# Deformable convolution on eight cores: tap weights in 32x32 tiles, two sample buffers, rows requested ahead, and the horizontal weight on ScalarE

## The chip, the cores and the metric

The kernel runs on the eight cores of one Trainium2 chip, two dies of four cores. Each core computes one half of the output channels of one of four images. The metric is the device time of one execution, in microseconds (us), on the slowest core.

## The reference

A first layer (an attention on the last 32x32 patch, stopped by a statistical test) changes one patch of x. The second layer is a bottleneck with a deformable convolution, and it is here that the change lies:

```
y   = relu(group_norm(conv1x1(x, w1)))              # 128 -> 32 channels
off = conv3x3(y, w_off)                             # 18 channels: dy, dx of 9 taps
v   = bilinear sample of y at (row + ky + dy, column + kx + dx), for 9 taps
z   = sum over the 9 taps of w_def[tap] @ v[tap]     # 32 -> 32 channels
out = relu(group_norm(conv1x1(y + z, w3)) + x)      # 32 -> 128 channels
```

Where all offsets stay within one pixel, a sample is a sum over 3x3 neighbours with weights that are products of a vertical and a horizontal triangle, max(0, 1 - distance).

## The kernel before

Phase 1 loads x and computes the first layer, y and its group norm. Phase 2 is the deformable convolution and the end of the layer. Phase 3 is a fallback for large offsets, not executed here. Phase 4 ends it.

Phase 2 works on eight **chunks** of 16 image rows. A chunk has 9 taps, called **slots** (s = 9 t + k, 72 in all). Three slots (one ky, three kx) make a **set** u; each set is sampled in two **steps** (n = 2 u and 2 u + 1, 48 in all), so a chunk is six steps. The 128 image columns lie in four strips on the four groups of 32 partitions; the 512 columns of a tile are a "main" part of 448 and a "rest" of 64.

For a slot the work passes through four engines:

- TensorE, `offsets(s)`: one bf16 matmul of 128x512 puts the horizontal distance into the bank `ps_d` and one the vertical distance into the bank `ps_y`.
- ScalarE, `distance(s)` and `fall(s)`: `away` = |ps_d|, then `ydown` = ps_y and `ady` = |ps_y|. Each has two buffers.
- VectorE, `triangle(s)`: `hat` = min(away, 1) - 1, the negative horizontal weight. GpSimd makes `hatp` = -hat.
- VectorE, `weigh(s, a)` for three vertical neighbours a writes products into `planes`.
- TensorE, `sample(n)`: fp32 matmuls in 32x32 tiles, four partition groups by two blocks at a time. The two blocks of a step go to different groups of output partitions. Even steps take blocks 0 and 1 (15 row groups), odd steps blocks 2 and 3 (13). They fill `ps_v`.
- ScalarE, `keep(n)`: two activations copy `ps_v` to `vs`, which has one buffer.
- TensorE, `add_taps(n)`: six fp32 matmuls with 128x128 block-diagonal weights `wbd` (two records each, so 12) add the taps of the step into the bank `ps_sum`.

Two further kinds of work share the bank `ps_side`, three uses per chunk: `("conv", 0)`, the offset convolution of a later chunk (TensorE `fill`, ScalarE `drain` into `x36`), and `("h", 0)`, `("h", 1)`, the last 1x1 convolution of an earlier chunk (one matmul; six small drains). GpSimd cuts `x36` into three bf16 parts and SyncE's queue copies them into `pxd` and `pyd`, the operands of `offsets`.

Every engine has its own fixed order of instructions. TensorE's in step n is: `offsets` of the first slot of the step, `add_taps(n - 2)`, the uses that are due, `offsets` of the second slot (even steps alone have one), `sample(n)`. ScalarE's is: first slot, `keep(n - 1)`, drains, second slot. The offsets of a slot are made about five steps ahead of the last of its uses. A wait stands wherever a buffer must be free: `ps_y` of slot s waits until `ady` of slot s - 1 is made (`y_ready`), `ydown` of slot s waits for the planes of slot s - 2.

Of the kernel before, what the change touches and what calls it, by code (L numbers as in the profile page):

```python
# [29 lines left out]
IC = C // 4  # L30
# [4 lines left out]
K = 3  # L35
# [35 lines left out]
TURN = (0, 1, 0, 1)  # L71
# [3 lines left out]
CONV_STEP = lambda t: max(0, 2 * K * (t - 1) - 2)  # L75
H_STEP = 2 * K + 2
# [3 lines left out]
ADD_AT = TAPS + 5  # L80
# [52 lines left out]
def phase1(nc, a, patch, xdp, xst, gn, h_all, first, last):  # L133
# [6 lines left out]
    with ExitStack() as ctx:  # L140
# [64 lines left out]
        wbd, sel2, w36, pxd, pyd, shifted, xw = first  # L205
# [60 lines left out]
        with nc.Block() as block:  # L266
# [29 lines left out]
            def _(pool):  # L296
# [24 lines left out]
                for dst, src in ((fixed, a["fixed"]), (sel32, a["sel"]), (w36[:, :, :], a["w36"]), (wbd[:, :, :, :], a["wbd"])):  # L321
                    pool.dma_start(dst, src).then_inc(first_loaded, 16)
# [410 lines left out]
def phase2(nc, patch, xdp, xst, gn, h_all, hstat, flag, xres, xres_ready, xown, out, out_stored, first, last):  # L733
# [6 lines left out]
    with ExitStack() as ctx:  # L740
        sb = lambda n, s, d=F32: ctx.enter_context(nc.sbuf_tensor(n, s, d))
        sem = lambda n: ctx.enter_context(nc.semaphore(n))
        wbd, sel2, w36, pxd, pyd, shifted, xw = first
# [8 lines left out]
        hatp = sb("hatp", [C, 2, BANK])  # L752
# [15 lines left out]
        (shifted_made, shifted_done, first_made, first_cleared, turned, shifted_loaded, xd_step, xd_made, xd_stored,  # L768
         side_filled, side_drained, cut_step, px_loaded, d_filled, y_filled, away_ready, y_ready, hat_ready, hatp_ready,
# [3 lines left out]
            "side_filled side_drained cut_step px_loaded d_filled y_filled away_ready y_ready2 hat_ready2 hatp_ready "  # L773
# [11 lines left out]
        V_AT = np.cumsum([0] + [K * width for width in WIDTHS]).tolist()  # L785
        SUM_AT = np.cumsum([0] + WIDTHS).tolist()

        def uses(n):

            found = [(("conv", 0), t) for t in range(1, CHUNKS) if n == CONV_STEP(t)]  # L790
            for b in range(2):
                if (n - H_STEP - b) % (2 * K) == 0 and n >= H_STEP + b:
                    found += [(("h", b), (n - H_STEP - b) // (2 * K))]
            return found

        FIRST_USES = [(("conv", 0), 0)]
        LAST_USES = [use for n in range(STEPS, STEPS + 2 * K) for use in uses(n) if use[0][0] == "h" and use[1] <= LAST]
# [20 lines left out]
        with nc.Block() as block:  # L818

            @block.sync  # L820
            def _(sp):
# [62 lines left out]
            def _(pool):  # L884
# [11 lines left out]
                def positive(s):  # L896
# [4 lines left out]
                    in_turn(nc.gpsimd.tensor_scalar(hatp[:, s % 2, :], hat[:, s % 2, :], -1.0, 1.0, ALU.mult, ALU.mult), hatp_ready, s + 1)  # L901
# [16 lines left out]
                for s in range(SLOTS):  # L918
                    t, k = divmod(s, TAPS)
                    positive(s)  # L920
# [11 lines left out]
            def _(act):  # L932
                def drain(use):
# [7 lines left out]
                    else:  # L941
                        for m in range(2):
                            q, half = 2 * n + m, slice(OWN * m, OWN * m + OWN)
                            source = ps_side[half, 0:MAIN].rearrange("p (r x) -> p r x", x=STRIDE)
                            for ph in range(2):
# [4 lines left out]
                                                        ps_side[half, MAIN:].rearrange("p (r x) -> p r x", x=EDGE), ACT.Copy)  # L950
# [13 lines left out]
                def keep(n):  # L964
                    act.wait_ge(v_filled, n + 1)
                    at_least(act, taps_added, n - 1)
                    for g in PAIRS[n % 2]:
                        done = nc.scalar.activation(vs[:, V_AT[g]:V_AT[g + 1]], ps_v[:, g, 0:K * WIDTHS[g]], ACT.Copy)  # L968
# [19 lines left out]
                for s in range(AHEAD):  # L988
                    distance(s)
                    fall(s)  # L990
                for n in range(STEPS):
                    for m, s in enumerate(taps_at(n)):
# [3 lines left out]
                        fall(s)  # L996
                    if n:
# [3 lines left out]
                    for s in taps_at(n)[1:]:  # L1001
                        distance(s)
                        fall(s)
                keep(STEPS - 1)
# [10 lines left out]
            def _(pe):  # L1015
                def fill(use):
                    (kind, n), t = use
                    at_least(pe, side_drained, NUMBER[use] - 1)
                    bank = ps_side
# [19 lines left out]
                def offsets(s):  # L1039
# [4 lines left out]
                    at_least(pe, y_ready, s)  # L1044
# [554 lines left out]
```

## Time and profile before

| | us |
|---|---|
| median of three runs | 494.2 |
| lowest and highest | 493.69 and 497.04 |
| the profiled execution, its own time | 493.11 |
| span of its slowest core (5) | 491.2 |
| spans of the eight cores | 480.3 to 491.2 |

The profiled execution has one trace for each core; the rows below are of core 5, the slowest, where nothing else is said. A time in a row is counted from the start of the span. PE is TensorE's matmul part, PEld its weight loads, DVE VectorE, ACT ScalarE, POOL GpSimd, SP SyncE with its queue. L1081 is a line of the kernel; an fp32 matmul has two records.

### The profile page before, as it was taken

What the parts mean: (1) busy time and instruction counts of PE and PEld (TensorE: products, weight loads), DVE (VectorE), ACT (ScalarE), POOL (GpSimd) and SP (SyncE); (2) the same over time, 40 slices, a digit from 0 to 9 for tenths busy, and PEclk for the clock granted to TensorE, in tenths of its full rate; (3) what the DMA queues carried; (4) which work ended last, traced back from release to release, by engine and by line L of the source; (5) the groups of instructions that cost most, each with busy time, mean ns of one, the idle gap of its engine ahead of it and who ended that gap; (6) DMA issues with size and microseconds to landing.
All of it is one profiled execution on the core that took longest, in us unless ns stands there. A gap on an engine that the chain in (4) does not pass through costs nothing.

```text
span 491.2 us, 18600 instructions; the slowest of 8 cores (480.3 to 491.2 us)
## 1 busy us (share of the span) xinstructions
PE 392.0 (80%) x8232; PEld 252.1 (51%) x8232; DVE 318.4 (65%) x588; ACT 230.1 (47%) x506; POOL 120.3 (24%) x128
## 2 busy tenths in 40 slices
PE   0766999797756328999999999999999999999300
PEld 0222434343322103678678777687787777778100
DVE  0225656464475728969879788798797887871281
ACT  1301313022201335556766856768668568573281
POOL 5000000501200013526234253272452532420000
PEclk9997978678575655899999999999999999999655
DMA  8999979999700482181711704406218021000056
GB/s 213 309 313 308 285 228 319 333 276 279 217 0 1 88 194 30 40 176 28 134 38 29 156 3 94 91 12 127 50 23 162 3 66 25 3 4 5 0 142 203
DMA packets 60917, 61.48 MB, mean 125 GB/s; under 512 B 34032, under 2 KB 49456, under 8 KB 60320
## 3 DMA queue, kind: packets, MB, share of 16 engines
q1 hardware_dynamic: 59792, 56.97, 44.6%
q0 software_dynamic: 464, 2.79, 1.7%
q8 instruction: 66, 1.08, 0.9%
q10 hardware_dynamic: 576, 0.48, 0.4%
q14 instruction: 19, 0.16, 0.1%
HBM read 51.33 MB, written 6.46 MB: 118 GB/s over the span
## 4 chain that ended last, share of the span: by engine, by line
PE 47%; DVE 5%; ACT 5%; issue 3%; SPq 3%; POOL 1%; DMA 1%; POOLq 0%; DVEq 0%; ACTq 0%
PE ps_v L1081 20%; PE ps_sum L1055 14%; PE ps_d L1043 3%; PE ps_side L1036 3%; PE ps_side L1027 3%; PE ps_y L1045 3%; DVE h_all L1217 2%; SPq L849 2%; ACT h_all L947 2%; SPq L855 1%; ACT away L956 1%; ACT ady L962 1%; ACT ydown L961 1%; DVE xres L1163 0%; DMA pxd<-cuts 0%
## 5 line engine op out<-in xcount | busy, mean ns | idle before, releaser
L1081 PE MATMUL ps_v<-planes,xT 32*32 32x252 f32 (+5 forms) x5376 | 125.5, 305 | 1.2 <-issue 1.2
L1081 PEld LDWEIGHTS ps_v<-planes,xT 32*32 32x32 f32 x5376 | 97.4, 105 | 36.2 <-issue 15.8
L901 POOL TENSOR_SCALAR hatp<-hat 128x512 f32<-128x512 f32 x72 | 67.3, 935 | 196.9 <-DVE hat L1117 190.5
L1055 PEld LDWEIGHTS ps_sum<-vs,wbd 128*128 128x128 f32 x576 | 78.7, 192 | 6.9 <-issue 1.1
L1055 PE MATMUL ps_sum<-vs,wbd 128*128 128x140 f32 (+2 forms) x576 | 78.8, 287 | 0.7 <-issue 0.7
L956 ACT ACTIVATE away<-ps_d 128x512 f32<-128x512 f32 x72 | 43.5, 604 | 70.9 <-PE ps_d L1043 70.7
L1117 DVE TENSOR_SCALAR hat<-away 128x512 f32<-128x512 f32 x72 | 41.5, 576 | 50.7 <-ACT away L956 50.7
L1133 DVE SCALAR_TENSOR_TENSOR planes<-ydown,hat 128x512 f32<-128x512 f32 x72 | 65.6, 911 | 0.8 <-ACT ady L962 0.6
L1127 DVE SCALAR_TENSOR_TENSOR planes<-ady,hat 128x512 f32<-128x512 f32 x72 | 55.3, 768 | 0.0
L1125 DVE SCALAR_TENSOR_TENSOR planes<-ydown,hatp 128x512 f32<-128x512 f32 x72 | 49.5, 688 | 0.0
L407 PE MATMUL ps_y<-xr,w_in 128*32 128x480 f32 x256 | 45.3, 742 | 3.6 <-issue 2.2
L968 ACT ACTIVATE vs<-ps_v 128x504 f32<-128x504 f32 (+1 forms) x96 | 42.9, 516 | 7.1 <-PE ps_v L1081 7.1
L961 ACT ACTIVATE ydown<-ps_y 128x512 f32<-128x512 f32 x72 | 43.0, 598 | 4.1 <-DVE planes L1125 3.5
L962 ACT ACTIVATE ady<-ps_y 128x512 f32<-128x512 f32 x72 | 43.7, 607 | 0.0
L1043 PE MATMUL ps_d<-pxd,sel 128*128 128x512 bf16 x72 | 29.2, 405 | 12.9 <-DMA pxd<-cuts 11.8
L531 DVE BATCH_NORM_STATS2 y2stat<-ps_y 128x6 f32<-128x480 f32 x32 | 21.1, 660 | 24.8 <-PE ps_y L407 24.6
L1045 PE MATMUL ps_y<-pyd,sel 128*128 128x512 bf16 x72 | 28.9, 401 | 3.9 <-ACT ady L962 3.8
L426 PE MATMUL ps_k<-patch,proj 128*32 128x512 f32 x32 | 18.2, 701 | 15.8 <-DMA others<-in_patches 15.8
L342 ACT ACTIVATE xres<-ps_y 128x256 f32<-128x256 f32 x16 | 6.2, 386 | 48.7 <-PE ps_y L416 48.7
L947 ACT ACTIVATE h_all<-ps_side 64x224 f32<-64x224 f32 x64 | 22.5, 352 | 13.6 <-PE ps_side L1036 13.1
L1027 PE MATMUL ps_side<-shifted,w 96*32 96x448 f32 x192 | 25.0, 616 | 3.1 <-ACT shifted L976 3.1
L319 POOL COPY shifted<-xres 32x2286 f32<-32x2286 f32 (+1 forms) x3 | 6.3, 2086 | 83.0 <-ACT xres L342 82.9
(216 smaller groups left out, 443.9 us busy)
## 6 DMA issues: line engine op xcount, KB each, us to landing
xr<-in_x SPq DMA_DIRECT2D x16, 1920.0 KB, 14.3
shifted<-xd_padded SPq DMA_DIRECT2D x21, 320.0 KB, 4.9
xres<-in_xown SPq DMA_DIRECT2D x16, 256.0 KB, 4.2
out<-h_all SPq DMA_DIRECT2D x14, 256.0 KB, 4.2
xw<-xd_padded SPq DMA_DIRECT2D x28, 80.0 KB, 3.5
xd_padded<-xres SPq DMA_DIRECT2D x4, 520.0 KB, 7.3
others<-in_patches SPq DMA_DIRECT2D x1, 1536.0 KB, 14.0
h_all<-in_sel POOLq DMA_DIRECT2D x1, 1152.0 KB, 5.9
```

What stands on the lines that cost most here:

```text
L407: mm = nc.tensor.matmul(ps_y2[IMG[b], h, 0:UNIT], wf, xr[:, j, b, h * UNIT:(h + 1) * UNIT], start=True, stop=True)
L901: in_turn(nc.gpsimd.tensor_scalar(hatp[:, s % 2, :], hat[:, s % 2, :], -1.0, 1.0, ALU.mult, ALU.mult), hatp_ready, s + 1)
L956: nc.scalar.activation(away[:, s % 2, :], ps_d[:, :], ACT.Abs).then_inc(away_ready, 1)
L961: nc.scalar.activation(ydown[:, s % 2, :], ps_y[:, :], ACT.Copy)
L962: nc.scalar.activation(ady[:, s % 2, :], ps_y[:, :], ACT.Abs).then_inc(y_ready, 1)
L1043: nc.tensor.matmul(ps_d[:, :], sel2[:, 0, k, :], pxd[:, t % 2, :], start=True, stop=True).then_inc(d_filled, 1)
L1045: nc.tensor.matmul(ps_y[:, :], sel2[:, 1, k, :], pyd[:, t % 2, :], start=True, stop=True).then_inc(y_filled, 1)
L1055: mm = nc.tensor.matmul(ps_sum[:, SUM_AT[g]:SUM_AT[g + 1]], wbd[:, TURN[g], K * ky + kx, :], vs[:, V_AT[g] + kx * WIDTHS[g]:V_AT[g] + (kx ...
L1081: mm = nc.tensor.matmul(out[IC * quad:IC * quad + IC], xT[part, t % 2, at + r * WINDOW:at + (r + 1) * WINDOW], moving, start=(r == i0 + ky ...
L1125: nc.vector.scalar_tensor_tensor(target, ydown[:, s % 2, :], 0.0, hatp[:, s % 2, :], ALU.max, ALU.mult).then_inc(planes_ready, 1)
L1127: nc.vector.scalar_tensor_tensor(target, ady[:, s % 2, :], -1.0, hat[:, s % 2, :], ALU.add, ALU.mult)
L1133: nc.vector.scalar_tensor_tensor(target, ydown[:, s % 2, :], 0.0, hat[:, s % 2, :], ALU.min, ALU.mult)
```

## The change

- **Tap weights.** `wtap` holds each tap's 32x32 weights four times, once for each partition group, in place of the block-diagonal `wbd` (128 x 9 x 32 values of fp32, 144 KB, where `wbd` had 1,152 KB). `add_taps(u)` now handles a whole set: for each kx, each of four partition groups and each of two **classes** of columns (0 to 232 and 232 to 512) one 32x32 matmul, 24 in all. Each class has its own bank in `ps_sum`. `add_up` adds in three pieces, not two.
- **Two sample buffers.** `vs` has two buffers, each of a whole set, and its columns are laid out in order. `add_taps` stands in even steps alone, from step 4, for the set two sets back.
- **Banks.** `ps_sum` takes two banks, so `ps_side` becomes the same bank as `ps_y`. Two waits are added on TensorE: a `fill` waits until the last placed `ps_y` is read (`y_ready`), and `offsets` waits for the drain of the last fill before it writes `ps_y`.
- **Order.** All uses but the first now fall in odd steps (conv in step 6 t - 11 for chunk t, h in steps 6 t + 9 and 6 t + 11), one in each. `load_shifted(t + 2)` stands before `place_cuts(t + 1)` on SyncE. `add_up` and `count` move by some slots.
- **The horizontal weight.** ScalarE makes `hat` = Relu(1 - away), behind `fall(s)`; VectorE's `triangle` is gone. GpSimd makes `hatn` = -hat, and VectorE takes the neighbours in the order 0, 1, 2; now neighbour 1 waits for GpSimd, not neighbour 0.

```diff
-TURN = (0, 1, 0, 1)
+TURN = (0, 1, 1, 0)
+COLUMNS_AT = (64, 232, 372, 0)
+REGULAR_AT = GROUP * EDGE
+CLASSES = ((0, 232, 0), (232, BANK, 1))
-CONV_STEP = lambda t: max(0, 2 * K * (t - 1) - 2)
-H_STEP = 2 * K + 2
+CONV_STEP = lambda t: max(0, 2 * K * (t - 1) - 5)
+H_STEP = 2 * K + 3
-ADD_AT = TAPS + 5
+ADD_AT = TAPS + 6
+COUNT_AT = 5
...
-        vs = sb("vs", [C, K * BANK])
+        vs = sb("vs", [C, 2, K, BANK])
-        ps_sum = ctx.enter_context(nc.psum_tensor("ps_sum", [C, BANK], F32))
+        ps_sum = ctx.enter_context(nc.psum_tensor("ps_sum", [C, len(CLASSES), BANK], F32))
-        ps_side = ctx.enter_context(nc.psum_tensor("ps_side", [C, BANK], F32))
+        ps_side = ps_y
...
                 for t in range(LAST):
+                    if t + 2 <= LAST:
+                        load_shifted(t + 2)
                     place_cuts(t + 1)
                     if t + 2 <= LAST:
-                        load_shifted(t + 2)
                         load_strips(t + 2)
...
+                def triangle(s):
+                    act.wait_ge(away_ready, s + 1)
+                    at_least(act, hatn_ready, s - 1)
+                    at_least(act, planes_ready, s - 1)
+                    nc.scalar.activation(hat[:, s % 2, :], away[:, s % 2, :], ACT.Relu, bias=1.0, scale=-1.0).then_inc(hat_ready, 1)
...
                 def keep(n):
                     act.wait_ge(v_filled, n + 1)
-                    at_least(act, taps_added, n - 1)
+                    at_least(act, taps_added, n // 2 - 1)
...
                 for s in range(AHEAD):
                     distance(s)
                     fall(s)
+                    triangle(s)
...
+                placed = {"y": 0, "side": 0}
+
                 def fill(use):
                     (kind, n), t = use
                     at_least(pe, side_drained, NUMBER[use] - 1)
+                    at_least(pe, y_ready, placed["y"])
+                    placed["side"] = NUMBER[use]
...
                     at_least(pe, y_ready, s)
+                    at_least(pe, side_drained, placed["side"])
+                    placed["y"] = s + 1
                     nc.tensor.matmul(ps_y[:, :], sel2[:, 1, k, :], pyd[:, t % 2, :], start=True, stop=True).then_inc(y_filled, 1)
 
-                def add_taps(n):
-                    u, pair = divmod(n, 2)
+                def add_taps(u):
                     t, ky = divmod(u, K)
-                    pe.wait_ge(v_kept, n + 1)
-                    if ky == 0 and pair == 0:
+                    pe.wait_ge(v_kept, 2 * u + 2)
+                    if ky == 0:
                         at_least(pe, sums_ready, t)
-                    for g in PAIRS[pair]:
-                        for kx in range(K):
-                            mm = nc.tensor.matmul(ps_sum[:, SUM_AT[g]:SUM_AT[g + 1]], wbd[:, TURN[g], K * ky + kx, :],
-                                                  vs[:, V_AT[g] + kx * WIDTHS[g]:V_AT[g] + (kx + 1) * WIDTHS[g]],
-                                                  start=(ky == 0 and kx == 0 and g == 0), stop=False, skip_group_check=True)
+                    for kx in range(K):
+                        for r in range(4):
+                            for c, (lo, hi, turn) in enumerate(CLASSES):
+                                part, quad = slice(IC * r, IC * r + IC), (r - turn) % 4
+                                mm = nc.tensor.matmul(ps_sum[IC * quad:IC * quad + IC, c, lo:hi], wtap[part, K * ky + kx, :], vs[part, u % 2, kx, lo:hi],
+                                                      start=(ky == 0 and kx == 0), stop=False, skip_group_check=True)
                     mm.then_inc(taps_added, 1)
...
-                    if n >= 2:
-                        add_taps(n - 2)
+                    if n % 2 == 0 and n >= 4:
+                        add_taps((n - 4) // 2)
...
-                triangle(0)
                 for s in range(SLOTS):
                     t, k = divmod(s, TAPS)
-                    weigh(s, 2)
-                    weigh(s, 1)
-                    if s + 1 < SLOTS:
-                        triangle(s + 1)
-                    weigh(s, 0)
+                    for a in range(K):
+                        weigh(s, a)
```

## Rows read from the trace of the kernel before

**Rows 1.** The page, busy time and share of the span of each engine.

```profile
PE 392.0 (80%) x8232; PEld 252.1 (51%) x8232; DVE 318.4 (65%) x588; ACT 230.1 (47%) x506; POOL 120.3 (24%) x128
```

**Rows 2.** Chain that ended last, TensorE's samples: start us, us, what.

```profile
223.14 2.27 PE ps_v L1081 x74
...
257.02 2.27 PE ps_v L1081 x74
...
356.13 2.27 PE ps_v L1081 x74
...
389.16 2.27 PE ps_v L1081 x74
...
420.92 2.27 PE ps_v L1081 x74
...
450.08 2.27 PE ps_v L1081 x74
```

**Rows 3.** Timeline of one set of steps: start us, us, engine, line.

```profile
321.60 1.49 PE L1055 MATMUL ps_sum<-vs,wbd 128*128 128x140 f32 x12
...
323.02 2.34 PE L1081 MATMUL ps_v<-planes,xT 32*32 32x84 f32 x104
...
325.29 0.39 PE L1043 MATMUL ps_d<-pxd,sel 128*128 128x512 bf16 x1
...
325.72 0.60 ACT L956 ACTIVATE away<-ps_d 128x512 f32<-128x512 f32 x1 [1.66 <-PE ps_d L1043]
...
325.73 1.73 PE L1055 MATMUL ps_sum<-vs,wbd 128*128 128x168 f32 x12
...
326.69 0.61 ACT L962 ACTIVATE ady<-ps_y 128x512 f32<-128x512 f32 x1
...
327.30 0.38 PE L1043 MATMUL ps_d<-pxd,sel 128*128 128x512 bf16 x1
...
327.83 2.76 PE L1081 MATMUL ps_v<-planes,xT 32*32 32x84 f32 x120
...
330.52 0.39 PE L1043 MATMUL ps_d<-pxd,sel 128*128 128x512 bf16 x1
```

**Rows 4.** Timeline around an h fill and a conv fill.

```profile
336.67 1.02 PE L1036 MATMUL ps_side<-sums,w3r 128*128 128x512 f32 x2
...
337.53 0.38 PE L1043 MATMUL ps_d<-pxd,sel 128*128 128x512 bf16 x1
...
337.73 0.71 ACT L947 ACTIVATE h_all<-ps_side 64x224 f32<-64x224 f32 x2 [0.43 <-PE ps_side L1036]
...
339.41 0.22 ACT L949 ACTIVATE h_all<-ps_side 64x64 f32<-64x64 f32 x1
...
348.23 0.96 PE L1027 MATMUL ps_side<-shifted,w 96*32 96x448 f32 x8
...
350.96 0.39 PE L1043 MATMUL ps_d<-pxd,sel 128*128 128x512 bf16 x1
```

**Rows 5.** ScalarE by form: count | busy us, mean ns | idle before.

```profile
L1012 ACT ACTIVATE h_all<-h_all,t 128x512 f32<-128x512 f32 x16 | 11.4, 802 | 1.8 <-DVE t L130 1.8
...
L356 ACT ACTIVATE h_all<-ps_q,bias 128x512 f32<-128x512 f32 x8 | 5.5, 690 | 2.1 <-PE ps_q L426 2.1
```

**Rows 6.** Windows: A:B, us, busy PE, PEld, DVE, ACT, POOL; PEclk, DMA, GB/s.

```profile
252.50:285.50 33.00, 32.84 (x822) 24.58 (x827) 27.86 (x42) 22.65 (x53) 13.39 (x13) 1.00 0.35 70
```

**Rows 7.** The same for core 0, as its sampling starts.

```profile
186.50:215.00 28.50, 24.58 (x684) 18.78 (x683) 24.21 (x33) 16.34 (x34) 13.34 (x14) 1.00 0.49 98
```

**Rows 8.** Timeline at the start of the sampling.

```profile
188.31 1.72 PE L1027 MATMUL ps_side<-shifted,w 96*32 96x448 f32 x8
...
207.77 0.44 PE L1043 MATMUL ps_d<-pxd,sel 128*128 128x512 bf16 x1 [0.72 <-DMA pyd<-cuts]
```

**Rows 9.** Phase 1: the tap weights' transfer (DMA view) and TensorE's timeline.

```profile
wbd<-in_wbd POOLq DMA_DIRECT2D x1, 1152.0 KB, 10.0
...
129.24 0.64 PE L416 MATMUL ps_y<-xr,w_in 128*32 128x256 f32 x3 [2.38 <-issue]
```

More of the change, by code:

```diff
@@ L204, in phase1 @@
         wts = sb("wts", [B * IC, B * PATCH])
-        wbd, sel2, w36, pxd, pyd, shifted, xw = first
+        wtap, sel2, w36, pxd, pyd, shifted, xw = first
         sizes = np.cumsum([0, 2 * TAPS * C, BANK, PADROWS * PW, PPIX, PPIX, PPIX]).tolist()
@@ L320, in _ @@
                 pool.wait_ge(y1_copied, TABLES_AFTER)
-                for dst, src in ((fixed, a["fixed"]), (sel32, a["sel"]), (w36[:, :, :], a["w36"]), (wbd[:, :, :, :], a["wbd"])):
+                for dst, src in ((fixed, a["fixed"]), (sel32, a["sel"]), (w36[:, :, :], a["w36"]), (wtap[:, :, :], a["wtap"])):
                     pool.dma_start(dst, src).then_inc(first_loaded, 16)
@@ L742, in phase2 @@
         sem = lambda n: ctx.enter_context(nc.semaphore(n))
-        wbd, sel2, w36, pxd, pyd, shifted, xw = first
+        wtap, sel2, w36, pxd, pyd, shifted, xw = first
         w3, same, g3, b3, last_loaded = last
@@ L791, in uses @@
             for b in range(2):
-                if (n - H_STEP - b) % (2 * K) == 0 and n >= H_STEP + b:
-                    found += [(("h", b), (n - H_STEP - b) // (2 * K))]
+                if (n - H_STEP - 2 * b) % (2 * K) == 0 and n >= H_STEP + 2 * b:
+                    found += [(("h", b), (n - H_STEP - 2 * b) // (2 * K))]
             return found
         FIRST_USES = [(("conv", 0), 0)]
-        LAST_USES = [use for n in range(STEPS, STEPS + 2 * K) for use in uses(n) if use[0][0] == "h" and use[1] <= LAST]
+        LAST_USES = [use for n in range(STEPS, STEPS + 2 * K + 6) for use in uses(n) if use[0][0] == "h" and use[1] <= LAST]
         USES = FIRST_USES + [use for n in range(STEPS) for use in uses(n)] + LAST_USES
@@ L1148, in add_up @@
                     rows = xw[:, t % XW_SETS, :].rearrange("p (r j) -> p r j", j=WINDOW)
[L1149 to L1152 removed]
+                    nc.vector.tensor_tensor(sums[:, 0:REGULAR_AT].rearrange("p (r x) -> p r x", x=EDGE), ps_sum[:, 0, 0:REGULAR_AT].rearrange("p (r x) -> p r x", x=EDGE),
+                                            rows[:, ZROWS + HALO:ZROWS + HALO + GROUP, W - EDGE - EDGE_FROM:WINDOW - HALO], ALU.add)
+                    for c, (lo, hi, turn) in enumerate(CLASSES):
+                        lo = max(lo, REGULAR_AT)
+                        first, after = (lo - REGULAR_AT) // STRIDE, (hi - REGULAR_AT) // STRIDE
+                        done = nc.vector.tensor_tensor(sums[:, lo:hi].rearrange("p (r x) -> p r x", x=STRIDE), ps_sum[:, c, lo:hi].rearrange("p (r x) -> p r x", x=STRIDE),
+                                                       rows[:, HALO + first:HALO + after, HALO:HALO + STRIDE], ALU.add)
+                    done.then_inc(sums_ready, 1)
                 def count(t, b):
@@ L1554, in layout @@
     w36[..., 0:2 * TAPS] = woff.transpose(4, 2, 3, 1, 0).reshape(K, IC, K, 2 * TAPS)
-    wbd = np.zeros((4, IC, 2, TAPS, 4, IC), np.float32)
-    for q in range(4):
-        for n in range(2):
-            wbd[(q + n) % 4, :, n, :, q] = i["L1_conv_w_def"].reshape(IC, IC, TAPS).transpose(1, 2, 0)
+    wtap = np.tile(i["L1_conv_w_def"].reshape(IC, IC, TAPS).transpose(1, 2, 0), (4, 1, 1))
     quarters = np.arange(PIX).reshape(QUARTERS, QROWS // STEP_ROWS, STEP_ROWS, W)
```

56 lines of the change are left out of this document (24 added, 32 removed).

## The prediction, made before the changed kernel ran

> **What bounds the kernel now.** I read the page first: TensorE is busy 80% of the span, VectorE 65%, ScalarE 47% [rows 1]. A share over the whole span mixes stages, so next came the chain of work that ended last. From the start of the sampling to behind its last sample at 450.08 it is TensorE almost alone, and it repeats: the last sample of a chunk starts at 356.13 and again at 389.16, 33.03 us later, with 2.27 us each [rows 2]. The windows say the same: in a chunk of 33.0 us TensorE is busy 32.84, VectorE 27.86, ScalarE 22.65, at a granted clock of 1.00 (2.4 GHz) [rows 6]. So the sampling, about 240 of 491 us, goes by TensorE's order of instructions, and the change is worth what it takes from or puts into that order. The other engines matter only where TensorE waits for them.
>
> **Where a chunk goes.** The timeline of one set of two steps [rows 3] runs from start to start: `add_taps` of the odd step 321.60 to 323.02, 1.42 us; sample 323.02 to 325.29, 2.27; two offset matmuls 325.29 to 325.73, 0.44; `add_taps` of the even step 325.73 to 327.30, 1.57; offsets and the turn to the sample 327.30 to 327.83, 0.53; sample 327.83 to 330.52, 2.69. With the 0.44 of the odd step's offsets a set is 9.36 us. The uses come on top: an h fill 336.67 to 337.53, 0.86; a conv fill 348.23 to 350.96, 2.73 [rows 4]. Three sets, one conv and two h fills are 32.5; the chunk has 0.5 more, mostly one wait for `ady` at the second h.
>
> **Tap weights in tiles.** The samples show what such a matmul costs. Block 0 streams 1,512 columns per partition group in 2.69 us, block 2 1,260 in 2.27: 0.42 us for 252 columns, 1.67 ns a column, and 0.17 us fixed [rows 3]. The second block of each step, 1,260 and 576 columns, adds nothing to this: two column classes on different output groups run side by side. In the new `add_taps` the classes have 232 and 280 columns for three kx. If they overlap as the blocks do, a set costs 3 x 280 x 1.67 = 1.40 us and 0.17 fixed; with the turn from one tile shape to the other (offsets to sample take 0.09 more than offsets to `add_taps`, 0.53 against 0.44 [rows 3]) 1.65 us. It was 1.42 + 1.57 = 2.99. **Removed: 1.34 us a set**, 4.0 a chunk. Bounds: 1.42 us for the set if shape and fill cost nothing; 3 x 512 x 1.67 + 0.26 = 2.8 us if the classes go one after the other. I take the samples' rate, as their tiles, type and pairing of output groups are the same. The Trainium skill ("TensorEngine Tiling (Array Packing)", Key Properties) says that changing the tiling mode drains the array; the 0.09 us is what the trace shows of it, and two more such changes a set are inside the 1.65.
>
> **The shared bank.** Now each odd step but few has one fill, and it stands right behind the offsets of the step's only slot. It waits until ScalarE has read this very `ps_y`. In [rows 3] the offsets start at 325.29, TensorE would be free at 325.73, and `ady` ends at 326.69 + 0.61 = 327.30; with 0.05 us to wake, the fill starts 2.05 us behind the offsets in place of 0.44. **Added: 1.61 us of idle TensorE per use**, with the sample queued behind it; `ydown` and `ady` have to pass, the Relu is behind them and adds nothing. Three uses a chunk are 4.8 us, more than the tiles give. The reverse wait, `ps_y` of the next step for the drain, is a near miss for h: six drains take 1.90 us (337.73 to 339.41 + 0.22 [rows 4]). ScalarE, from the offsets of the odd step: slot until 2.5, two copies 0.9, drains until 5.4. TensorE gets to that `ps_y` at 2.05 + 0.86 + 0.09 + 2.27 + 0.22 = 5.5. I take nothing, at most 0.3 us an h.
>
> **The Relu on ScalarE.** No row has an SBUF Relu with one pointer operand. Nearest are an Identity with a bias pointer, 0.69 us, and the final Relu with two pointers, 0.80 [rows 5]; `away` has 0.60 [rows 3] and follows its neighbour after 0.49. I take 0.69 and, as starts overlap by 0.1, 0.6 from start to start; bounds 0.49 and 0.71. Nine in a chunk bring ScalarE from 22.65 to about 28.3 of 33.6 us [rows 6]. The cover is TensorE's order: in an even step ScalarE has two slots and two copies, 4.8 us from its start 0.43 behind the offsets, and TensorE takes 5.3. If it ran over by 0.5 us, the next `away` and so each fill would be late by as much. VectorE loses nine of 42 instructions a chunk; its 27.86 us was not the bound, so this is worth nothing directly. GpSimd's negation stays in number, behind the Relu instead of VectorE; planes are made some five steps ahead of need, so one microsecond more there is hidden.
>
> **A chunk after.** 3 x (9.36 - 1.34) + 3 x 1.61 + 2 x (0.86 + 0.09) + 2.73 + 0.09 = 33.6 us, against 33.03: **0.6 slower**. The four chunks of steps 12 to 35 give +2.4. Steps 6 to 11 took 257.02 - 223.14 = 33.9 [rows 2]: -0.3. Steps 36 to 41 have no conv and one odd step without a use: 3 x 8.02 + 2 x (1.61 + 0.95) + 0.1 = 29.3, against 420.92 - 389.16 = 31.8 [rows 2], in which TensorE also waited about 1 us: -2.5. In steps 42 to 47 there are no offsets behind step 44, so the last two h fills don't wait: three adds 4.95, samples 14.9, offsets and turns about 2.8, two h fills 1.9, together 24.5 against 450.08 - 420.92 = 29.2: -4.7. The tail keeps two adds behind the last sample, the first of them beside the last copies of ScalarE: two sets at 1.65 us where two half sets stood at 2.99 together, +0.3 us, which the wait that the first no longer has gives back: nothing.
>
> **Start.** The first conv fill (188.31 [rows 8]) waits for slot 4, now behind four Relus: about 2 us. The second conv moves into step 1 and waits too. Against that, step 3 no longer waits for `pyd` (0.72 us at 207.77 [rows 8]), steps 2 and 3 have no adds, and the conv at step 4 is gone. By slots I come to within 0.5 us of before at step 5; taken as nothing, bounds 3 either way. Moving `load_shifted` ahead is what makes the conv in step 1 possible, as its rows land some 5 us behind the first fill; otherwise it costs nothing.
>
> **Phase 1.** `wbd`, 1,152 KB, takes 10.0 us to land while TensorE sits idle for 2.38 us ahead of 129.24 for its next columns of x [rows 9]. One megabyte less in that stretch can give between nothing and 2.4; I take 1.2.
>
> **Sum.** -1.2 + 0 - 0.3 + 2.4 - 2.5 - 4.7 = -6.3 on the profiled execution's 493.1 (span 491.2): 486.8. The median shown is 1.1 above that execution: **488 us**.
>
> **Rivals.** (1) *ScalarE becomes late.* The fill's wait hangs on `ady`; if ScalarE is behind at each odd step by 0.3 to 0.6 us, 20 fills and as many samples move: 20 x 0.5 = +10, 498. For it: only 0.5 us of slack in an even step; against it: each wait of TensorE gives ScalarE time to catch up. 0.14. (2) *The classes don't overlap.* Same partition group twice in a row, where the samples go round the four groups first. If the order forbids overlap, an add costs 2.8: 24 x 1.15 = +28, 515, slower than before; it decides from 1.9 us an add on. Against it: the blocks of the samples. 0.09. (3) *The clock.* TensorE now idles in each set; were the clock to fall for a seventh of the time to 0.50, some 14 us, 502. Against it: core 0 was busy 24.58 of 28.50 us, 86%, as the sampling began, and kept 1.00 [rows 7]; here it would be 85%. 0.07. (4) *Row tiles of one bank go one after the other*: four times 1.4 us, 5.9 an add, 24 x 4.2 = +101, 589. The samples write one bank from four partition groups and take 2.69, which speaks against it; the Trainium skill states it so ("TensorEngine Tiling (Array Packing)", Restrictions and Gotchas). 0.02. (5) *The change doesn't do what it says*, in the good sense: the waits are part hidden, or phase 1 and the start give all they can: 472 to 483. 0.10.
>
> **How the numbers follow.** My case, 483 to 492, has 0.58. A measurement here tells about 1% from no change, so faster means under 489.3 and slower over 499.1. Faster: three quarters of my case and rival 5, 0.53. Slower: rivals 2 to 4 and a little of 1, 0.20. Same: 0.27. The range reaches from 481 to 501; it leaves out rivals 2, 3 and 4, and half of 5.
>
> **What would show it.** `ps_sum` in groups of 48 records, about 1.6 us each; over 2.2 is rival 2. Ahead of nearly each `ps_side` fill 1.6 us idle, released by `ady`; 2.1 and more is rival 1. Chunks of 33.6 us in mid-phase and 24.5 us at the end. A granted clock of 1.00 from about 215 us on. The last sample starts about 6 us earlier than 450.08 [rows 2]. Wrong it would be above all if the fill's wait were not paid in full.

## The result

The changed kernel takes 527.72 us (median of 10 runs, 522.59 to 532.45), the kernel before took 493.95 in the same comparison (10 runs, 491.27 to 497.04): ratio **1.0645, interval [1.06, 1.0691]**. It is 6% slower, where 488 us, 1% faster, was forecast, and the time lies outside the range of 481 to 501. Ratios and intervals compare only executions in which neither die ran longer at a lower clock, so they are not the quotients of the medians beside them.

One profiled execution, medians over the 8 cores, read from each core's first x-offset matmul and the first matmuls of its samples of step 5 and step 47:

| us | before | after | forecast |
| --- | --- | --- | --- |
| start of the sampling (first offsets to sample 5) | 43.2 | 50.7 | 43 |
| sample 5 to sample 47 | 225.2 | 246.1 | 220 |
| slowest core's span | 491.2 | 523.5 | 484.9 |

So the loss is inside the sampling: 7.5 us at its start, 21 us behind it, where 5 us less were forecast. The time at which a core makes its first offsets differs by 7 us from core to core in either trace (173.0 to 180.6 before, 175.5 to 182.4 after), so the 1.2 us forecast for phase 1 can't be told.

### The profile page after: what moved, and what is told of

The parts are those of the page before. It is cut to its first block, busy times and chain, and to the rows that moved or that the text cites. A ratio compares the mean times of both kernels' runs of the same rounds, so it can differ in the third digit from the quotient of the medians.

```text
span 523.5 us, 19829 instructions; the slowest of 8 cores (511.4 to 523.5 us)
## 1 busy us (share of the span) xinstructions
PE 380.8 (73%) x8808; PEld 206.1 (39%) x8808; DVE 276.1 (53%) x524; ACT 263.9 (50%) x578; POOL 119.0 (23%) x128
## 3 DMA queue, kind: packets, MB, share of 16 engines
q8 instruction: 70, 1.15, 0.9%
## 4 chain that ended last, share of the span: by engine, by line
PE 48%; issue 9%; DVE 5%; SPq 2%; DMA 2%; ACT 2%; POOL 0%; ACTq 0%; DVEq 0%
PE ps_v L1100 24%; PE ps_sum L1075 8%; PE ps_y L1053 4%; PE ps_y L1044 4%; PE ps_d L1060 4%; PE ps_y L1064 3%; DVE h_all L1229 2%; DMA shifted<-xd_padded 1%; SPq L851 1%; SPq L857 1%; PE ps_y L1049 1%; ACT h_all L950 1%; DVE xres L1179 0%; DMA pxd<-cuts 0%; DVE xres L1181 0%
## 5 line engine op out<-in xcount | busy, mean ns | idle before, releaser
L904 POOL TENSOR_SCALAR hatn<-hat 128x512 f32<-128x512 f32 x72 | 64.5, 895 | 231.0 <-ACT hat L965 207.0
L1140 DVE SCALAR_TENSOR_TENSOR planes<-ydown,hat 128x512 f32<-128x512 f32 x72 | 53.6, 745 | 80.3 <-ACT hat L965 78.5
L1143 DVE SCALAR_TENSOR_TENSOR planes<-ady,hatn 128x512 f32<-128x512 f32 x72 | 49.5, 687 | 24.7 <-POOL hatn L904 24.7
L1145 DVE SCALAR_TENSOR_TENSOR planes<-ydown,hatn 128x512 f32<-128x512 f32 x72 | 55.3, 768 | 0.0
L965 ACT ACTIVATE hat<-away 128x512 f32<-128x512 f32 x72 | 47.3, 657 | 0.0
L1075 PE MATMUL ps_sum<-vs,wtap 32*32 32x280 f32 (+1 forms) x1152 | 42.6, 379 | 1.8 <-issue 1.7
L1060 PE MATMUL ps_d<-pxd,sel 128*128 128x512 bf16 x72 | 29.3, 407 | 14.0 <-DMA pxd<-cuts 11.7
L1044 PE MATMUL ps_y<-shifted,w 96*32 96x448 f32 x192 | 27.7, 672 | 15.1 <-issue 9.1
L1053 PE MATMUL ps_y<-sums,w3r 128*128 128x512 f32 x32 | 22.0, 777 | 20.9 <-issue 18.0
L1075 PEld LDWEIGHTS ps_sum<-vs,wtap 32*32 32x32 f32 x1152 | 26.0, 104 | 15.5 <-issue 13.2
L950 ACT ACTIVATE h_all<-ps_y 64x224 f32<-64x224 f32 x64 | 22.5, 352 | 10.0 <-PE ps_y L1053 9.3
```

What stands on the lines that cost most here:

```text
L904: in_turn(nc.gpsimd.tensor_scalar(hatn[:, s % 2, :], hat[:, s % 2, :], -1.0, 1.0, ALU.mult, ALU.mult), hatn_ready, s + 1)
L965: nc.scalar.activation(hat[:, s % 2, :], away[:, s % 2, :], ACT.Relu, bias=1.0, scale=-1.0).then_inc(hat_ready, 1)
L1044: mm = nc.tensor.matmul(bank[WINDOW * q:WINDOW * q + WINDOW, 0:MAIN], w36[:, ky, :], shifted[:, HALO - 1 + ky:HALO - 1 + ky + ROWS, STRIDE ...
L1060: nc.tensor.matmul(ps_d[:, :], sel2[:, 0, k, :], pxd[:, t % 2, :], start=True, stop=True).then_inc(d_filled, 1)
L1075: mm = nc.tensor.matmul(ps_sum[IC * quad:IC * quad + IC, c, lo:hi], wtap[part, K * ky + kx, :], vs[part, u % 2, kx, lo:hi], start=(ky == 0 ...
L1140: nc.vector.scalar_tensor_tensor(target, ydown[:, s % 2, :], 0.0, hat[:, s % 2, :], ALU.max, ALU.mult)
```

## Profile after

The page, busy time by engine, answers to [rows 1]:

```profile
PE 380.8 (73%) x8808; PEld 206.1 (39%) x8808; DVE 276.1 (53%) x524; ACT 263.9 (50%) x578; POOL 119.0 (23%) x128
```

TensorE is busy 11 us less, and the span is 32 us longer. Now the chain of work that ended last, on the slowest core (start us, us, what), through an h step, an even step and the next h step; it answers to [rows 3]:

```profile
255.45 1.50 issue
256.94 1.10 PE ps_y L1053 x2
258.04 2.27 PE ps_v L1100 x73
...
260.85 1.57 PE ps_sum L1075 x41
...
262.96 2.55 PE ps_v L1100 x104
265.51 2.96 issue
268.47 0.35 PE ps_v L1100 x8
268.81 0.32 PE ps_d L1060
269.13 0.21 PE ps_y L1064
269.35 1.50 issue
270.85 2.04 PE ps_y L1053 x2
272.89 3.89 PE ps_v L1100 x75
```

Most of it is the forecast: the add takes 1.57 us, the fill stands 1.50 us behind its offsets. Two things are not. At 265.51 TensorE stops for 2.96 us eight matmuls short of the end of a sample, where it waits for no other engine ("issue"). And the fill behind it takes 2.04 us in place of 1.10, the sample 3.89 in place of 2.27. The windows of that core tell why (columns as in [rows 6]):

```profile
257.00:268.40 11.40, 8.51 (x270) 5.27 (x270) 6.78 (x11) 7.65 (x19) 4.86 (x5) 1.00 0.84 159
269.00:276.00 7.00, 5.50 (x92) 2.77 (x94) 2.40 (x3) 4.60 (x12) 3.97 (x4) 0.52 0.01 2
458.20:482.60 24.40, 24.40 (x839) 17.02 (x842) 12.97 (x23) 18.63 (x45) 5.40 (x7) 1.00 0.02 5
```

The granted clock is 1.00 until the stop and 0.52 over the 7 us after it, that is nearly all at the lower level of 1.2 GHz. In the first window the DMA engines are busy 84% of the time. The third window is the last stretch, steps 42 to 47, with no DMA to speak of: no stop, TensorE busy throughout, 24.4 us where 24.5 was forecast.

What the DMA engines did around the stop (40 slices of 258 to 268 us; then the instruction queue with packets, MB and share of 16 engines, and the row loads with KB each and us to landing):

```profile
DMA  5999997979999899999999999999999910000000
...
q8 instruction: 2, 0.03, 1.4%
shifted<-xd_padded SPq DMA_DIRECT2D x3, 320.0 KB, 6.7
```

They are full without a break from 260 to 266, with the three row loads of a chunk, which land after 6.7 us. Among the packets are two of an instruction queue, 16 KB each (the page has 70 of them, 1.15 MB). Counted in the records of this stretch, one mostly comes 250 to 285 TensorE instructions behind the last; the first of these two came at 259.33, the second at 265.91, 386 instructions behind it, when the loads were nearly done. It ended at 267.20, and TensorE went on at 268.47.

The profile doesn't say whose instructions a packet holds, but two counts point to TensorE. The page before has 66 of these packets for 16,464 records of TensorE (PE and PEld), the page after 70 for 17,616: some 250 a packet in both. And of TensorE's 44 stops of 1 us and more inside a sample or an add, on the eight cores of after, each ended 1.2 to 1.6 us behind the end of such a packet. The waits of 1.50 us at the fills show no such spacing: on core 2 they ended 1.2 to 4.2 us behind one.

Before, on core 5, from 234 to 248 us, the same rows came behind the placements and ahead of the strips and `xres`:

```profile
DMA  2002579999999979999986512795792788989510
...
q8 instruction: 2, 0.03, 1.0%
shifted<-xd_padded SPq DMA_DIRECT2D x3, 320.0 KB, 4.7
```

```profile
242.21 0.68 issue
```

The transfers came in two bursts with a valley between (slices 22 to 25). Here, too, a packet was late: it came at 240.17, 390 instructions behind the last and at the end of a burst of 5.5 us, and ended at 241.50. But TensorE stopped for 0.68 us only. So the kernel before was close to the same stop, and in its middle only two stops on eight cores reached 1 us.

At the start, the chain on the slowest core of after answers to [rows 8]:

```profile
189.80 0.61 PE ps_y L1064
190.41 1.65 issue
192.06 1.72 PE ps_y L1044 x8
...
198.36 6.86 DMA shifted<-xd_padded
205.22 0.14 issue
205.36 1.72 PE ps_y L1044 x8
```

The conv of step 1 waits for its rows, which are asked for only behind the first conv and take 6.9 us; TensorE itself is idle for 2.86 of them. In step 3 it stops twice more, for 1.74 and 1.72 us. Both convs run at the lower clock (1.72 us for a group that takes 0.96 at the higher one). The Relu, for [rows 5], and the two classes of taps in groups by form:

```profile
L965 ACT ACTIVATE hat<-away 128x512 f32<-128x512 f32 x72 | 47.3, 657 | 0.0
L1075 PE MATMUL ps_sum<-vs,wtap 32*32 32x280 f32 x576 | 42.4, 399 | 0.1
L1075 PE MATMUL ps_sum<-vs,wtap 32*32 32x232 f32 x576 | 36.6, 359 | 1.7 <-issue 1.7
```

## The experiments

Theory A, formed on this: moved ahead of the cut placements, the row loads come straight behind strips and `xres` transfers, fill the DMA engines for 7 us, TensorE's next block of instructions comes late, it stops, and the granted clock falls behind the stop. Theory B: the bank shared with `ps_y` and the density of TensorE's work bring the clock down by themselves. "Middle" is sample 5 to sample 47, "start" the offsets to sample 5, medians over the cores as in the table above (43.2 and 225.2 before, 50.7 and 246.1 after).

**1. No row loads behind the first.** Chunks 2 to 7 use the rows of chunk 1, so the output differs.

```diff
 sp.wait_ge(side_filled, number("conv", 0, t - 1))   # load_shifted
+if t > 1: return    # placed ahead of this wait
-pe.wait_ge(shifted_loaded, 16 * K * t)
+pe.wait_ge(shifted_loaded, 16 * K)
```

> The changed kernel without the loads of the rows for chunks 2 to 7 (the offset convolution of those chunks reads the rows of chunk 1, so its output differs; everything else, and every instruction of the engines, is kept). Theory A (the row loads fill the DMA engines, TensorE's instruction blocks come behind them, TensorE stops for 2 to 3 us inside a sample and its clock then falls): the stops inside the samples of steps 10, 16, 22 are gone, the granted clock stays at 1.00, chunks take 33.6 to 34.5 us instead of 38.4 to 39.7, and the conv fill of step 1 no longer waits 7 us: about 490 to 496 us. Theory B (the 48 small matmuls per set make TensorE's instruction stream too dense, whatever the DMAs do): stops stay, chunks of 38 us, only the start is 7 us shorter: about 520.

493.27 us, ratio 1.0094 [1.005, 1.0138]; start 44.4, middle 229.8. Two chunks of its slowest core:

```profile
254.50:288.80 34.30, 29.61 (x887) 18.02 (x886) 21.84 (x35) 26.80 (x62) 13.09 (x13) 1.00 0.21 39
288.90:323.60 34.70, 30.07 (x894) 18.23 (x902) 22.23 (x35) 26.96 (x62) 13.40 (x14) 1.00 0.20 38
```

The clock stays at 1.00 from 194 to 460 us on this core, with the waits of 1.50 us at the fills all kept. On the eight cores it falls to 0.50 four times in the middle, in after 31 times. Theory B falls, as bank and adds are those of after. Without the row loads 5.5 of 6.45% are gone: some 27 us hang on them. This run takes the loads away, not back to their old place; number 8 tests the place.

**2. The adds as 128x128 again**, one block-diagonal weight for both classes; output differs.

```diff
-for r in range(4): ... ps_sum[IC*quad:IC*quad+IC, c, lo:hi], wtap[part, ...], vs[part, ...]
+ps_sum[:, c, lo:hi], wbd[:, K * ky + kx, :], vs[:, u % 2, kx, lo:hi]
```

> The changed kernel with the adds of the taps as 128x128 matmuls again, six per set in two classes, everything else as changed (one block-diagonal set of weights for both classes, so the output differs). Theory A: the instruction stream is a sixth thinner, but the row loads stay where they are: stops inside samples remain in most chunks, and each add costs 2.6 to 2.8 us instead of 1.6, so slower than the changed kernel by up to 24 x 1.1 = 26 us, less what TensorE's idle time absorbs: 535 to 555. Theory B: the stops vanish with the dense adds, which gives back 4.5 us a chunk and about cancels the slower adds: 520 to 530, clock 1.00.

514.13 us, 1.0536 [1.0474, 1.0597]. An add is 2.59 us, 1.02 more than with tiles, some 22 us in the middle; yet the middle takes 246.8, as after. Two chunks:

```profile
263.20:299.90 36.70, 32.21 (x787) 22.22 (x790) 22.29 (x35) 27.22 (x62) 13.39 (x14) 1.00 0.33 63
299.90:336.50 36.60, 32.11 (x779) 22.17 (x778) 22.19 (x35) 27.12 (x62) 13.27 (x14) 1.00 0.35 63
```

The loads are there and the stops are rare: 6 of 1 us and more in the middle on eight cores, where after has 34. TensorE gets through some 100 fewer matmuls in a longer chunk (787 against 887), so it is not out of instructions when a block is late; that reading is argued. Neither theory's number held: that stops need load and a fast consumer of instructions together was in neither.

**3. Fills in `ps_d`,** read by one operation of ScalarE, not two.

```diff
-ps_side = ps_y
+ps_side = ps_d      # the fill waits for away_ready, the x offsets for side_drained
```

> The changed kernel with the side bank shared with ps_d in place of ps_y: the fill waits for away (read first), not for ady. Theory C (each fill waits a fixed 1.5 us for the last reader of the shared bank): the wait falls to 0.6 us, the next ps_d waits at most 0.3 us for the drain, so 20 x 0.7 = 14 us faster than the changed kernel, about 513, and less idle time may also keep the clock up. If the wait is only where TensorE would have idled anyway (behind late planes or instructions): no change, 525 to 530.

500.44 us (4 runs), 1.022 by the medians; the runs give no interval. Middle 229.4. The stops are all there, though; they stand at the end of the sample, where they meet a wait of the fill or of the offsets. On the slowest core, at the end of the sample of step 10, PE's row is:

```profile
259.54 0.61 PE L1064 MATMUL ps_y<-pyd,sel 128*128 128x512 bf16 x1 [4.38 <-issue]
```

TensorE has 30 idle pieces of more than 1.56 us in the middle on eight cores, as many as in after, and 29 of them ended 1.3 to 1.6 us behind the end of an instruction packet. So this edit takes nothing off the stops. It shortens the waits around them, and the time at 0.50 falls from 20 to 12 us (medians over the cores). Its 4.2 points and the 5.5 of number 1 are more together than the 6.45 that were lost: the two costs overlap and can't be added.

**4. The Relu back on VectorE,** as before.

```diff
-nc.scalar.activation(hat[...], away[...], ACT.Relu, bias=1.0, scale=-1.0)
+nc.vector.tensor_scalar(hat[...], away[...], 1.0, -1.0, ALU.min, ALU.add)
```

> The changed kernel with the horizontal weight made on VectorE again, as before the change, all else kept. If the Relu is hidden, as predicted: within 3 us of the changed kernel, 525 to 530. If ScalarE's added 0.65 us per slot delays the fills (rival 1 of the prediction): 5 to 10 us faster, 518 to 523.

518.34 us, 1.0581 [1.0518, 1.0644], which overlaps the interval of after. The Relu is at most a few us of 32.

**5. Rows in one piece.** Rows kept with their border columns: pieces of 10,400 bytes, not 512.

```diff
-keep("shifted", [K * IC, ZROWS, W])
+keep("shifted", [K * IC, ZROWS, PW])
-sp.dma_start(shifted[...], xdr[:, row:row + ZROWS, n:n + W])
+sp.dma_start(shifted[...] as one line, xdp[:, row * PW + n:(row + ZROWS) * PW + n])
```

> The changed kernel with one edit: the rows of a chunk are kept in shared memory with their two border columns, so that each partition's share is one piece of 20 x 130 x 4 = 10,400 bytes rather than 20 pieces of 512 bytes; bytes, waits and the place of the request are unchanged. Theory A (TensorE's next block of instructions stands in the DMA engines behind the thousands of small packets of the row load, TensorE stops 2 to 3 us, and the granted clock falls afterwards): with few, large packets the block comes sooner, the stops inside samples shrink under 1 us, the clock stays at 1.00 from chunk to chunk, chunks take 34 to 36 us as with the row loads left out, the time is 488 to 498 us, ratio 1.00 to 1.02 of the kernel before. Theory B (the bytes of the load, not its packets, hold up the block): the same 1 MB moves, stops of 1.5 us and more stay, 515 to 528 us. Theory C (the density of TensorE's work alone brings the clock down): clock stays at 0.83 to 0.85, 520 to 530 us.

516.87 us, 1.0582 [1.0494, 1.067]; start 49.0, middle 248.7. The chain of its slowest core:

```profile
217.29 2.60 PE ps_v L1100 x105
219.89 3.48 issue
223.37 0.34 PE ps_v L1100 x7
```

The stops are as long as ever: 33 pieces of more than 1.56 us in the middle on eight cores, against 30. **The part of theory A on small packets falls**: what holds up the packet of instructions is the unbroken load, not the size of its packets.

**6, 7. Rows in one piece with the fills in `ps_d`; rows in one piece in the kernel before.**

> The previous edit and, with it, the fills moved to the bank of the x offsets, ps_d, which is read by one operation of ScalarE rather than two. Theory A: no stops, clock 1.00, and every fill waits about 0.6 us less than the 1.5 us of the changed kernel, so chunks of 33 to 34 us, 484 to 490 us, ratio 0.98 to 1.00: as fast as the kernel before or faster. Theory B or C: 495 to 503 us as with the bank alone.

> The kernel before with only the rows in one piece. Theory A: its trace has no stop of TensorE inside a sample in its middle chunks, which take 33.0 us at a clock of 1.00, so that only the start of the second phase (where conv and sample wait for the first row load, and the clock is low) can gain: 0 to 3 us, ratio 0.993 to 1.00. Rival: the small packets slow the strips and cut placements as well; then chunks shorten too and it gains over 5 us.

1.0158 [1.0074, 1.0242], middle 228.6; and 1.0037 [1.0005, 1.0069]. Large packets bring nothing to either.

**8. Rows behind the cuts again**, with all else changed.

```diff
+place_cuts(t + 1)
 if t + 2 <= LAST:
     load_shifted(t + 2)
-place_cuts(t + 1)
```

> The changed kernel with only the order on SyncE undone: the rows of chunk t+2 are requested behind the cut placements of chunk t+1, as before. If the request's new place is the fault (it meets TensorE's block fetch in the step ahead of a fill), the stops move or vanish and the time falls to 500 to 510 us. If any place meets a fetch, since the small packets keep the DMA engines busy for 7 us of a chunk and TensorE takes a new block every 1 to 1.5 us of samples, the stops stay as long and the time stays at 520 to 530 us. With the fill of the conv now earlier by up to three steps, it may also wait for its rows, which would add up to 2 us a chunk.

555.48 us, 1.1376 [1.1281, 1.1471], the slowest of all. Not the stops: each conv fill, now three steps earlier, waits for its rows.

```profile
293.51 5.68 DMA shifted<-xd_padded
299.19 0.14 issue
299.33 1.72 PE ps_y L1043 x8
```

On that core steps 6 to 35 take 44.9 to 47.9 us a chunk. The new place of the load was needed; only it has a price of its own. The expectation's "new block every 1 to 1.5 us of samples" isn't what the traces have: in before and after no two packets of the instruction queue start less than 3.2 us apart in the sampling.

**9. Rows spread.** Asked for where SyncE stood idle, behind the placements and ahead of the strips, each of the three behind another sample.

```diff
 for n in range(K):                       # load_shifted
+    if t > 2 and n: sp.wait_ge(v_filled, CONV_STEP(t - 1) + n)
...
+load_shifted(2)                           # ahead of the loop
 place_cuts(t + 1)
+load_shifted(t + 3)
 load_strips(t + 2)
```

> The changed kernel with the row loads from chunk 3 on requested elsewhere: right behind the cut placements and ahead of the strips of the chunk before (SyncE stood idle there for 6 us), and each of the three behind another sample of TensorE, so that no more than 320 KB are asked for at once. Bytes, packets and what is computed are the same. With the rows in one piece (5 runs, 516.9 us) the stops of 2 to 3.5 us stayed although small packets were gone, so theory A is now: it is an unbroken stretch of 7 us of full DMA load, whatever its packets, that holds up TensorE's block; before, placements and strips broke it up. It expects no stop over 1 us inside samples after step 5, clock 1.00 in chunks 2 to 7, chunks of 34.5 to 35.5 us as with the row loads left out, and only the start still bad (sample of step 5 at 228 to 234): 495 to 502 us, ratio 1.01 to 1.025. Rival (a load anywhere costs a stop, since TensorE now needs blocks faster): stops only move to other samples, 515 to 528 us.

514.99 us, 1.0481 [1.0374, 1.0588]; middle 238.9. The chain of its slowest core, the place where after had 2.96:

```profile
261.08 2.55 PE ps_v L1105 x104
263.63 1.31 issue
264.95 0.35 PE ps_v L1105 x8
...
265.83 1.50 issue
267.33 1.10 PE ps_y L1058 x2
268.42 2.27 PE ps_v L1105 x73
```

The stop is 1.31 us. The clock stays at 1.00 behind this one and falls to 0.50 for 3.4 us behind each of the three later ones, of 1.27, 0.78 and 0.76 us. Same bytes, same packets, 7 us off the middle. I expected the stops gone. Strips and `xres` (eight and two requests) still move there; that they cause what is left is argued.

**10. And the conv of chunk 2 at step 4 again**, rows asked for behind the first placements.

> The previous edit, and the conv fill of chunk 2 back from step 1 to step 4, with its rows requested behind the cut placements of chunk 1 as before. Theory: at the start 5 to 9 us were lost because conv(2) in step 1 waited 6.9 us for its rows; the sample of step 5 starts at 221 to 225 instead of 228 to 234, and 5 to 8 us come off the previous run: 489 to 496 us. Rival: the start is held by its own clock and blocks, then under 2 us come off.

514.68 us, 1.0461 [1.0384, 1.0538]. The start is 45.6 in place of 51.1, but the middle 241.4 in place of 238.9, with a new stop of 1.3 to 2.9 us in step 6 on seven of the eight cores; that the rows which now move there cause it is argued. The 5 us are in the start as expected, and nearly none of them arrives.

**11, 12. And the fills in `ps_d`; and rows in one piece.**

> The previous kernel with the fills in the bank ps_d. Theory: each of 23 fills waits for one operation of ScalarE (0.34 us) rather than two (0.94 us) behind its offsets, so some 0.6 us off each fill where TensorE sets the pace, 14 us at most; ps_d's own later sharing gives part back, as the last chunk of the earlier run with this bank showed (26.2 us against 24.3). Chunks 33 to 34 us, 482 to 488 us in all, ratio 0.985 to 1.00. Rival: with the stops gone the pace is set by ScalarE or VectorE, then nothing comes off.

> The previous kernel with the rows in one piece as well. Theory: only the waits for rows at the start get shorter, 0 to 3 us off the previous run; in the kernel before the same edit gave nothing (ratio 1.004).

495.28 us, **0.9995 [0.9934, 1.0057]**, middle 223.4; and 1.0038 [0.9995, 1.008]. Timeline and then a window of number 11, slowest core:

```profile
268.59 0.38 PE L1069 MATMUL ps_y<-pyd,sel 128*128 128x512 bf16 x1
269.49 0.96 PE L1049 MATMUL ps_d<-shifted,w 96*32 96x448 f32 x8 [0.52 <-issue]
```

```profile
259.60:293.40 33.80, 29.91 (x887) 18.53 (x886) 22.04 (x35) 26.91 (x62) 13.26 (x14) 1.00 0.34 68
```

The wait at a fill is 0.52 us, not 1.50. I had put 0.6 us off each. Here are TensorE's waits in the middle (us in all, times, longest), on the slowest core of number 10 (223 to 470 us) and then of number 11 (223.4 to 447.6):

```profile
PE ps_y L1058 <- issue: 17.9, 12, 1.5
PE ps_y L1049 <- issue: 7.5, 5, 1.5
```

```profile
PE ps_d L1058 <- issue: 5.6, 10, 0.8
PE ps_d L1049 <- issue: 2.6, 5, 0.5
PE ps_d L1067 <- ACT h_all L957: 8.5, 11, 1.1
```

The fills, 17 in the middle, give back 16 us, but the next offsets now wait for the drain, and over half of it is gone again. The middle lost 18 us against number 10. The other two thirds come with it: by medians over the cores the pauses inside samples and adds fall from 7 to 2 us, and the time at 0.50 from 13.7 to 1.7, which is 6 us of work. With that all of the loss of the changed kernel is back.

**13, 14. The fill inside the sample**, a quarter in, and in its middle.

```diff
 for m, (g, r) in enumerate(...):          # sample(n)
+    if m == 5:                            # 9 in the second
+        for use in uses(n): fill(use)
```

> The kernel with spread rows, the later conv of chunk 2 and the fills in ps_d, and with each fill moved from ahead of its sample to behind the 5th group of four matmuls inside it (0.6 us in), its drain on ScalarE ahead of the triangle and the copies of the sample before, and the y offsets ahead of the x offsets in the step behind it. The 0.9 us wait at each fill is then covered by the start of the sample, the drain by the rest of it. Theory (the waits at the fills set the pace): chunks of 31.0 to 32.5 us instead of 33 to 34, 472 to 483 us, ratio 0.96 to 0.985. Rival (VectorE with 27.9 us and ScalarE with 22.7 + 6.2 us a chunk, or the copies that now come later, set it): chunks stay at 33 us and over, 488 to 500 us.

> The same with the fill behind the 9th group, in the middle of the sample. If the wait ahead of the fill was still there in the previous run, this is faster by up to 0.3 us a fill, 7 us in all; if the drain of 1.9 us behind the fill is what is late next, it is slower by up to 0.6 us a fill, 14 us in all. I expect slower by 2 to 8 us.

491.76 us, 1.0105 [0.9981, 1.0229], and 505.83, 1.0363 [1.0261, 1.0466]. The wait at the fill is gone and the time is not, as the rival had it. In windows of number 13 ScalarE is busy 27.2 us of a chunk, and the chain passes through it: its drains, then `hat`, the copies, `away` and `ady`, until the next `ps_y`. One such window:

```profile
358.00:390.40 32.40, 30.66 (x895) 18.42 (x898) 23.35 (x35) 27.18 (x61) 13.83 (x14) 1.00 0.22 41
```

**15, 16. The Relu on VectorE in 13 and in 11.**

> The kernel with the fills a quarter into the sample, and the horizontal weight back on VectorE as in the kernel before (ScalarE loses 9 Relu of 0.66 us a chunk, some 6 us; VectorE gains as many operations, 22.5 to about 28 us busy a chunk). Theory (ScalarE's chain sets the pace there): chunks of 31 to 32.5 us instead of 32.5 to 34, 475 to 487 us, ratio 0.965 to 0.995. Rival (the order of drain, copies and offsets, not ScalarE's load): 487 to 495 us.

> The kernel with spread rows, later conv of chunk 2 and fills in ps_d ahead of the sample, with the horizontal weight back on VectorE. There TensorE's own chain and the wait at each fill set the pace in the chunks, with ScalarE late at a few places only: 0 to 5 us off, 488 to 495 us, ratio 0.985 to 1.00. Rival (the Relu is free here as in the changed kernel): the same within 1%.

492.06 us, 0.9943 [0.9896, 0.9989], and 489.55 us, **0.9897 [0.9858, 0.9935]**: number 16 is 1% faster than the kernel before. A chunk of it has ScalarE at 22.06 us and VectorE at 26.55:

```profile
326.70:359.10 32.40, 28.64 (x878) 18.46 (x886) 26.55 (x44) 22.06 (x52) 13.02 (x13) 1.00 0.36 71
```

The Relu, free in the changed kernel within what number 4 can tell, costs some 1% once TensorE waits less: 0.9995 against 0.9897 in one pair, 1.0105 against 0.9943 in the other; in both pairs the intervals just overlap.

## Why the prediction was wrong

- **What bounds the kernel** held in the main: TensorE's own order, chunk by chunk, but with stops in it that no engine's order explains.
- **Tap weights in tiles** held: 1.57 us an add against 1.65. The classes overlap, as the samples' blocks do, and rivals 2 and 4 are out. Four row tiles write one bank together here, in different output quarters; one after the other they would take 5.9 us by the estimate of rival 4. The Trainium skill ("TensorEngine Tiling (Array Packing)", Restrictions and Gotchas) states that different row tiles cannot access the same PSUM bank simultaneously. By that rule the adds would take the 5.9 us; the measured 1.57 decides against it for such tiles.
- **The shared bank** held in size: 1.50 us of idle against 1.61. It is the largest single cost that was forecast. Numbers 10 and 11 tell what another bank is worth, 4.7% or 18 us of the middle; only a third of it is the waits themselves, the rest the stops and the clock beside them.
- **The Relu** held for this kernel: 657 ns against 690, and no later `ady` (rival 1); the fill's wait is 1.50.
- **The chunk** of 33.6 us: with the row loads away the undisturbed chunk is 34.3. With them it took 38.4 to 39.7 in the first four chunks of the slowest core, and 32.0 in steps 36 to 41 against 29.3. The last stretch, which has no loads, took 24.4 against 24.5.
- **The step that failed** is the sentence in *Start*: moving `load_shifted` ahead "otherwise costs nothing". I had counted the instructions that SyncE passes, and not what else uses the DMA engines meanwhile. In its new place 1 MB follows strips and `xres` with no gap; the engines are full for 7 us; TensorE, now 1.42 us a set faster through more and shorter instructions (1.57 us for 2.99), stops for 2 to 3 us inside a sample, in steps 10, 16, 22 and 28. Shown: without the loads the stops are short and 27 us are gone (1); with the loads spread the stop more than halves and 7 us are gone (9); with slower adds the stops are rare at the same loads (2). That it is the 16 KB packet of the instruction queue which TensorE waits for rests on the counts and times given with the profile after; no run moved the packets by themselves.
- **The start**, "taken as nothing, bounds 3 either way", also missed: 7.5 us. I had the rows of step 1 land "some 5 us behind the first fill" and took its conv to be covered; on core 2 the first fill ended at 197.46, the rows landed 7.8 us later, and the conv waited 2.86. Without the loads the start is 44.4 (1).
- **The clock**, rival 3, was argued down with a row that holds only idle in short pieces [rows 7]. On that it was nearly right: with waits of 1.5 us at each fill, four of eight cores kept 1.00 through the middle and four fell to 0.50 once (1). It is behind the stop of 2 to 3 us, with the next fill's wait 0.9 us behind it, that the clock was at 0.50 again and again, for 3.4 to 6.8 us on this core. Per stop that is 0.94 us on the fill and 1.62 on the sample, by four stops 10 us; the four stops themselves are 10 us. Together they are 20 of the 29 us by which the middle of this core, 248.7, is over the forecast of 220. By number 1 and the medians, 16 of 26 us hang on the loads; the middle is 229.8 without them, and those 10 us over the forecast are not traced.

What stays open: whether a stop of a given length brings the clock down (in number 9, core 3, one of 1.31 us did not, and those of 1.27, 0.78 and 0.76 did); and which of strips, `xres` and rows holds up a block most.

## What to carry to other kernels

A transfer that is moved costs what it does to other transfers, the instruction packets among them, and not only an issue slot: lay it over the DMA row of the profile, and see whether it closes a gap between two bursts, above all where the same edit makes TensorE go through its instructions faster. Where two engines are near the pace, an operation that is free on one of them while waits are in the way will be the bound as soon as these are gone.

## What the runs showed of the hardware

- TensorE stopped for up to 4.1 us in the middle of a run of matmuls with all operands ready, when the DMA engines had been full without a break for 4 to 7.5 us (the 30 longest of after); packets of 10,400 bytes did so as well as packets of 512 (5). Each of the 44 stops of 1 us and more ended 1.2 to 1.6 us behind the end of a 16 KB packet of the instruction queue.
- Idle pieces of 1.5 us in each of three steps a chunk left the granted clock at 1.00 for 266 us on one core, and on eight cores it fell four times in the middle (1). With the stops of after beside them it fell 31 times, to 0.50 for 3.4 to 10.2 us (after).
- A wait for one operation of ScalarE on a bank in place of two took 0.98 us off each fill, 0.52 for 1.50, and put waits of up to 1.1 us ahead of the next offsets (11).
